# Second unit's input between the halves of the first weight, first unit by graph and feature half, new issue lists

**Profiler page.** The page is one execution under the profiler, slowest core; times in us unless marked ns, Lnnn a source line. Parts: engine busy times, 40 slices in busy tenths (PEclk is TensorE's granted clock), DMA queues, the critical chain, the costliest instruction groups (busy, mean ns, idle before and its releaser), DMA issues.

```text
span 323.5 us, 7548 instructions; the slowest of 8 cores (320.4 to 323.5 us)
## 1 busy us (share of the span) xinstructions
PE 313.5 (97%) x2502; PEld 293.6 (91%) x2502; DVE 276.9 (86%) x759; ACT 266.1 (82%) x776; POOL 103.6 (32%) x144
## 2 busy tenths in 40 slices
...
DMA packets 5654, 10.53 MB, mean 33 GB/s; under 512 B 752, under 2 KB 1136, under 8 KB 5616
## 3 DMA queue, kind: packets, MB, share of 16 engines
...
## 4 chain that ended last, share of the span: by engine, by line
PE 69%; DVE 4%; ACT 3%; issue 2%; POOL 1%; DVEq 0%; ACTq 0%
PE bank L408 13%; PE bank L409 13%; PE bank L410 13%; PE bank L419 10%; PE bank L605 4%; PE bank L625 3%; PE bank L526 3%; PE bank L638 2%; PE bank L675 2%; PE bank L688 2%; PE bank L561 2%; PE bank L591 1%; PE bank L505 1%; ACT page L777 1%; PE bank L446 1%
## 5 line engine op out<-in xcount | busy, mean ns | idle before, releaser
L1338 POOL TENSOR_TENSOR page<-page,stat 128x512 f32<-128x512 f32 x30 | 31.7, 1057 | 69.2 <-DVE stat L1165 44.0
L838 ACT ACTIVATE page<-page,stat 128x128 f32<-128x128 f32 x128 | 49.9, 407 | 2.6 <-DVE stat L1160 2.5
L419 PE MATMUL bank<-ident,page 128*128 128x128 f32 x336 | 48.6, 274 | 1.8 <-DVE page L1022 1.6
L419 PEld LDWEIGHTS bank<-ident,page 128*128 128x128 f32 x336 | 38.3, 141 | 5.2 <-DVE page L1022 2.1
L408 PE MATMUL bank<-page_f32r,mlp_w_hi 128*128 128x256 f32 x128 | 38.7, 302 | 1.7 <-DVE page_f32r L1038 1.7
L409 PE MATMUL bank<-page_f32r,mlp_w_hi 128*128 128x256 f32 x128 | 36.5, 285 | 0.0
L410 PE MATMUL bank<-page_f32r,mlp_w_lo 128*128 128x256 f32 x128 | 36.4, 284 | 0.0
L1022 DVE TENSOR_SCALAR page<-x,stat 128x256 f32<-128x256 f32 x64 | 24.6, 428 | 10.0 <-POOL stat L1313 9.9
L1311 POOL TENSOR_TENSOR stat<-stat,eps_t 128x2 f32<-128x2 f32 x32 | 10.0, 314 | 65.4 <-DVE stat L1017 65.4
L1328 POOL TENSOR_TENSOR page<-page,stat 128x256 f32<-128x256 f32 x16 | 10.4, 647 | 59.0 <-DVE stat L1073 59.0
L408 PEld LDWEIGHTS bank<-page_f32r,mlp_w_hi 128*128 128x128 f32 x128 | 24.8, 194 | 2.7 <-DVE page_f32r L1038 2.1
...
## 6 DMA issues: line engine op xcount, KB each, us to landing
...
```

The lines of the kernel that those rows point to most:

```text
L419: last = nc.tensor.transpose(psum[:, i * P:(i + 1) * P], s, ident[:, :])
L838: last = nc.scalar.activation(z[:, h * N:(h + 1) * N], z[:, h * N:(h + 1) * N], ACT.Exp, bias=row_max(u)[:, g * HEADS + h:g * HEADS + h + ...
L1338: nc.gpsimd.tensor_tensor(z, z, spread(row_inv(u)[:, g * HEADS:(g + 1) * HEADS]), ALU.mult).then_inc(S[f"b{l}_norm"], 1)
```

**Old kernel.**

- time, median of 3 runs: 325.74 us (325.01 to 326.66)
- span of the profiled execution, slowest core (4): 323.5 us; the eight cores 320.4 to 323.5 us
- TensorE busy: 313.5 us (97%), 2502 products
- VectorE busy: 276.9 us (86%)
- ScalarE busy: 266.1 us (82%)
- GpSimd busy: 103.6 us (32%)
- granted clock, 40 slices of 8.1 us: 0.9 0.9 0.7, then 0.9 or more
- DMA: 10.53 MB; busy tenths 6 9 8 8 in the first four slices

**Computes.**

```python
h = jnp.maximum(_layernorm(x, axis=-1), 0.0)
# layer 0
out = relu(h @ mlp1_w + mlp1_b)                 # x: 128 graphs of 128 nodes, 256 features; hidden 512
residual = out
out = elu(_gat(relu(out), None, W_fc, a_fc)) + residual     # h1 = out @ W_fc, scores, softmax, att @ h1, elu
out = relu(out @ mlp2_w + mlp2_b)
residual = out
out = elu(_gat(relu(out), adj, W_hand, a_hand)) + residual
x = x + relu(out)
# layer 1: 4-head graph attention; layer 2: masked q/k/v attention; layer 3: bilinear scores q k^T by W1, W2, values by W3
```

**Patch.** SyncE issues x1 between the two halves of the first weight. The first unit is normalised with a signal for each graph, and transposed by graph; the two feature halves go to two banks (`xt`, `xt0`), are split half by half, and m1 of unit 0 takes first the one feature half for all outputs, then the other. The warming products go from 8, 4 and 7 in three calls to 6 and 3 in two. The order of the steps on every engine and the tables of pages, row pairs and banks are new.

```diff
-             dict(fold=2, xt=1, m1=2, h1=2, s1=1, p1=1, v1=2, m2=1, h2=1, s2=1, p2=1, v2=1, y0=1).items()}
+             dict(fold=2, xt=1, xt0=1, m1=2, h1=2, s1=1, p1=1, v1=2, m2=1, h2=1, s2=1, p2=1, v2=1, y0=1).items()}
...
+        def halved(u):
+            return G + u
...
                 load_x(0)
-                load_weight("w_mlp1")
+                load_weight("w_mlp1", 0)
+                load_x(1)
+                load_weight("w_mlp1", 1)
                 sp.dma_start(vectors[:, :], ins["vectors"]).then_inc(vectors_loaded, 16)
-                load_x(1)
                 load_weight("w_fc")
...
-                    for _ in range((8, 4, 7)[k]):
+                    for _ in range((6, 3)[k]):
                         nc.tensor.matmul(bank("m1", 0, 0)[:, 0:P], ident[:, :], ident[:, :], start=True, stop=True)
...
+                def xt_first(u, g):
+                    pe.wait_ge(S["axn_ready"], at(u, G, g))
+                    for c, name in enumerate(("xt", "xt0")):
+                        psum = claim(name, u) if g == 0 else bank(name, u)
+                        last = nc.tensor.transpose(psum[:, g * P:(g + 1) * P], cols(tile("axn", u), G)[:, g, c * P:(c + 1) * P], ident[:, :])
+                        if g == G - 1:
+                            last.then_inc(J[name].full, 1)
+
+                def m1_first(u, c):
+                    pe.wait_ge(*taken(("xt", "xt0")[c], u))
+                    need_split(u, "w_mlp1", c)
+                    for j in range(2):
+                        psum = claim("m1", u, j) if c == 0 else bank("m1", u, j)
+                        for i in range(2):
+                            last = three(psum[:, i * T:(i + 1) * T], both(mlp1_w, ALL, c, slice((2 * j + i) * P, (2 * j + i + 1) * P)),
+                                         both(halves("ain", u), ALL, c, ALL), (c, i) == (0, 0), (c, i) == (FC - 1, 1))
+                        if c == FC - 1:
+                            last.then_inc(J["m1"].full, 1)
+
                 def xt(u):
-                    pe.wait_ge(S["axn_ready"], at(u, 1, 0))
-                    if u == 0:
-                        pe.wait_ge(ident_ready, 2)
+                    pe.wait_ge(S["axn_ready"], halved(u))
...
-                warm(0, 0); warm(0, 1); xt(0); warm(0, 2); m1(0, 0); m1(0, 1); xt(1); m1(1, 0); m1(1, 1); h1(0, 0); xt(2); h1(0, 1); h1(1, 0)
+                warm(0, 0); xt_first(0, 0); xt_first(0, 1); warm(0, 1); m1_first(0, 0); xt(1); m1_first(0, 1); m1(1, 0); m1(1, 1); h1(0, 0)
+                h1(0, 1); h1(1, 0); xt(2); xt(3); s1(0); h1(1, 1); m1(2, 0); p(0, 0); m1(2, 1); v1(0, 0); xt(4); v1(0, 1); s1(1); m1(3, 0)
...
+                def xt_hi_first(u, c):
+                    name = ("xt", "xt0")[c]
+                    act.wait_ge(*full(name, u))
+                    if c == 0:
+                        room(act, "ain", u, 0)
+                    nc.scalar.activation(tile("ain", u, 0)[:, c * T:(c + 1) * T], bank(name, u)[:, 0:T], ACT.Relu).then_inc(S["a_hi_ready"], 1)
...
-                weight_hi(0, 0); weight_hi(0, 1); xt_hi(0); weight_hi(0, 2); weight_hi(0, 3); weight_hi(0, 4); m1(0, 0); m1_hi(0, 0); xt_hi(1)
-                m1(0, 1); weight_hi(0, 5); m1_hi(0, 1); m1(1, 0); m1_hi(1, 0); weight_hi(0, 6); m1(1, 1); m1_hi(1, 1); h1(0, 0); xt_hi(2)
+                weight_hi(0, 0); xt_hi_first(0, 0); xt_hi_first(0, 1); weight_hi(0, 1); xt_hi(1); weight_hi(0, 2); m1(0, 0); m1(0, 1); m1_hi(0, 0)
+                m1_hi(0, 1); weight_hi(0, 3); weight_hi(0, 4); weight_hi(0, 5); m1(1, 0); m1(1, 1); m1_hi(1, 0); m1_hi(1, 1); h1(0, 0)
...
+                def a_normalise_first(u):
+                    dve.wait_ge(S["a_rstd"], at(u, 1, 0))
+                    room(dve, "axn", u)
+                    for g in range(G):
+                        nc.vector.tensor_scalar(cols(tile("axn", u), G)[:, g, :], x[u][:, g, :], mv(u)[:, g, 0:1], rs(u)[:, g:g + 1],
+                                                ALU.subtract, ALU.mult).then_inc(S["axn_ready"], 1)
...
+                def xt_lo_first(u, c):
+                    name = ("xt", "xt0")[c]
+                    dve.wait_ge(S["a_hi_ready"], c + 1)
+                    if c == 0:
+                        room(dve, "ain", u, 1)
+                    r = slice(c * T, (c + 1) * T)
+                    nc.vector.scalar_tensor_tensor(out=tile("ain", u, 1)[:, r], in0=bank(name, u)[:, 0:T], scalar=0.0, in1=tile("ain", u, 0)[:, r],
+                                                   op0=ALU.max, op1=ALU.subtract).then_inc(J[name].taken, 1)
...
-                zero_folds(0); row_consts(0); a_stats(0); a_normalise(0); weight_lo(0, 0); xt_lo(0); weight_lo(0, 1); a_stats(1); a_normalise(1)
-                weight_lo(0, 2); weight_lo(0, 3); xt_lo(1); m1_lo(0, 0); a_stats(2); m1_lo(0, 1); weight_lo(0, 4); a_normalise(2); m1_lo(1, 0)
-                weight_lo(0, 5); a_stats(3); weight_lo(0, 6); m1_lo(1, 1); xt_lo(2); dots(0, 0, 0); a_normalise(3); a_stats(4); dots(0, 0, 1)
+                zero_folds(0); row_consts(0); a_stats(0); weight_lo(0, 0); a_normalise_first(0); a_stats(1); xt_lo_first(0, 0); xt_lo_first(0, 1)
+                a_normalise(1); weight_lo(0, 1); xt_lo(1); weight_lo(0, 2); m1_lo(0, 0); m1_lo(0, 1); weight_lo(0, 3); weight_lo(0, 4)
+                weight_lo(0, 5); a_stats(2); m1_lo(1, 0); a_stats(3); m1_lo(1, 1); dots(0, 0, 0); dots(0, 0, 1); a_normalise(2); a_normalise(3)
...
-                y_c(4); p_c(6); y_c(5); p_c(7); y_c(6); y_c(7)
+                h_c(7); y_c(4); y_c(5); p_c(7); y_c(6); y_c(7)
```

More of the change, by code:

```diff
@@ L16 @@
 BANK_JOBS = (
[22 rows of a table removed]
[20 rows of a table added]
 )
 PAGE_TILES = (
[53 rows of a table removed]
[53 rows of a table added]
 )
 ROW_PAIRS = (
-    "brow:0:0 brow:2:0 brow:4:0 brow:6:0",
-    "brow:1:0 brow:3:0 brow:5:0 brow:7:0",
+    "brow:3:0 brow:6:0 brow:7:0",
+    "brow:0:0 brow:1:0 brow:2:0 brow:4:0 brow:5:0",
 )
@@ L292, in ends @@
                 "w": lambda: [(w_split, u + 1)], "f": lambda: [(J["fold"].taken, u + 1)], "adj": lambda: [(consts_ready, 2)],
-                "axn": lambda: [full("xt", u)], "ain": lambda: [full("m1", u, 1)], "o1": lambda: [(S["out1_split"], at(u, 2, k))],
+                "axn": lambda: [full("xt" if u else "xt0", u)], "ain": lambda: [full("m1", u, 1)], "o1": lambda: [(S["out1_split"], at(u, 2, k))],
                 "amid": lambda: [full("h1", u, 1)], "bmid": lambda: [full("m2", u)], "ah": lambda: [full("v1", u, 1)],
@@ L346, in load_x, with load_weight @@
                     sp.dma_start(flat(x[u]), ins["x"][u]).then_inc(x_loaded[u], 16)
-                def load_weight(name):
+                def load_weight(name, chunk=None):
                     for i, (n, w, cs) in enumerate(w_parts):
-                        if n == name:
+                        if n == name and chunk in (None, cs.start):
                             step = w[0].shape[2]
@@ L715, in _ @@
-                y_c(4); p_c(6); y_c(5); p_c(7); y_c(6); y_c(7)
+                warm(0, 0); xt_first(0, 0); xt_first(0, 1); warm(0, 1); m1_first(0, 0); xt(1); m1_first(0, 1); m1(1, 0); m1(1, 1); h1(0, 0)
+                h1(0, 1); h1(1, 0); xt(2); xt(3); s1(0); h1(1, 1); m1(2, 0); p(0, 0); m1(2, 1); v1(0, 0); xt(4); v1(0, 1); s1(1); m1(3, 0)
+                fold(0, 0); m1(3, 1); h1(2, 0); p(1, 0); m2(0, 0); v1(1, 0); m2(0, 1); h1(2, 1); h2(0); v1(1, 1); h1(3, 0); s2(0); xt(5); h1(3, 1)
+                s1(2); p(0, 1); m2(1, 0); v2(0); m2(1, 1); s1(3); m1(4, 0); p(2, 0); y0(0); xt(6); h2(1); p(3, 0); v1(2, 0); v1(2, 1); v1(3, 0)
@@ new lines, in _ @@
+                bx(0, 1); v1(3, 1); s2(1); m1(4, 1); f_l1(0); nodes(0, 1); p(1, 1); m2(2, 0); v2(1); m2(2, 1); s_l1(0, 0); s_l1(0, 1); h1(4, 0)
+                h1(4, 1); y0(1); h2(2); m1(5, 0); m1(5, 1); bx(1, 1); m2(3, 0); bp(0, 1, 0); bp(0, 1, 1); m2(3, 1); s1(4); s2(2); f_l1(1); v_l1(0)
+                h1(5, 0); xt(7); m1(6, 0); h2(3); p(4, 0); s_l1(1, 0); bx(0, 2); m1(6, 1); s_l1(1, 1); p(2, 1); v1(4, 0); v2(2); v1(4, 1)
+                qk(0, "2k"); qk(0, "2q"); s2(3); nodes(1, 1); y0(2); s_l2(0); h1(5, 1); bp(1, 1, 0); bp(1, 1, 1); p(3, 1); nodes(0, 2); v_l1(1)
@@ new lines, in _ @@
+                bx(2, 1); v2(3); s1(5); m1(7, 0); bp(0, 2, 0); fold(0, 1); m1(7, 1); f_l1(2); bx(1, 2); bp(0, 2, 1); nodes(2, 1); y0(3); v_l2(0)
+                qk(1, "2k"); s_l1(2, 0); s_l1(2, 1); qk(1, "2q"); m2(4, 0); p(5, 0); m2(4, 1); bx(3, 1); v1(5, 0); s_l2(1); v1(5, 1); f_l1(3)
+                y_l2(0); h1(6, 0); h2(4); bp(2, 1, 0); bp(2, 1, 1); nodes(1, 2); s_l1(3, 0); v_l1(2); s2(4); nodes(3, 1); h1(6, 1); h1(7, 0)
+                p(4, 1); bx(2, 2); s_l1(3, 1); s1(6); bp(1, 2, 0); v2(4); qk(2, "2k"); qk(2, "2q"); bp(3, 1, 0); y0(4); bp(1, 2, 1); m2(5, 0)
@@ new lines, in _ @@
+                s_l2(2); m2(5, 1); bx(4, 1); p(6, 0); nodes(2, 2); v_l2(1); x_c(0); f_l1(4); bp(3, 1, 1); h2(5); v_l1(3); v1(6, 0); v1(6, 1); g_c(0)
```

(106 more changed lines are left out.)

126 lines of the change are left out of this document (14 added, 112 removed), and 148 rows, old and new, of tables (BANK_JOBS, PAGE_TILES).

**After the run.** New time over old: 1.0465, so slower.

| | before | after |
|---|---|---|
| time, median | 325.79 us (325.01 to 326.66) | 340.83 us (340.39 to 341.66) |
| ratio | | 1.0465, 95% interval 1.0438 to 1.0492 |
| span of the profiled execution | 323.5 us | 338.7 us |
| TensorE busy | 313.5 us | 317.1 us |
| VectorE busy | 276.9 us | 292.2 us |

The change made the kernel 15.0 us slower. TensorE was idle for 323.5 - 313.5 = 10.0 us and is now idle for 338.7 - 317.1 = 21.6 us; the other 3.6 us of the longer span stand in its busy time, although it does 2482 products instead of 2502. VectorE's busy time grew by 15.3 us for practically the same instructions (760 against 759), and its idle time did not move (46.6 and 46.5 us).

A forecast was written before the change was run, and what follows sets the result against it. It took nearly gapless TensorE work behind the start as the bound. Closed waits of 3.1 us plus a clock dip of 1.7 us, at most 4.8 us, less about 1.4 us, gave 322.3 us, range 320.3 to 325.2.

The forecast's parts named there:

- Step 1: At the start, TensorE's waits of 1.43 and 1.69 us for the second unit's normalised x and split input close: 3.1 us.
- the sum: Gains at the start: closed waits 3.1 us and clock dip 1.7 us, at most 4.8 us, less about 1.4 us.
- Step 2: From 17.0 to 20.6 us, the granted clock of 0.53 most likely goes with the closed waits: 1.7 us.
- the warning: Fewer warming products leave longer idle time before the transposes, so the clock may drop once more there; no size given.
- Step 3: Behind the start TensorE works almost without gaps, so whatever is won there, at most 4.8 us, should reach the end.
- the fourth x: The fourth unit's x, ahead of an operand of h1(1, 0) in VectorE's list, may be held by DMA; within 1.4 us.
- two other delays: Second weight half later with 0.63 us conversion on ScalarE; first fc products wait for such conversions; within the 1.4 us.
- Step 4: Behind the start, the new lists cost nothing in the expected time; the sum has no term for them.
- slower case: New lists open gaps of some 6 us behind the start, in the middle or tail: 327.5 us; slower 0.08.
- Step 5: In the tail, with 4.42 us of work in 8.5 us, the chain stays unchanged.

**Why the prediction was wrong.**

The prediction was 322.3 us, range 320.3 to 325.2; the kernel took 340.8 us, 15.0 us more than before.

**The main cause** is that in the new lists VectorE's operations with two SBUF operands, and its tensor_scalars, run at the same time as GpSimd's wide operations, and are held up by them (wide: on 256 or 512 elements per partition). In the kernel before this lengthened VectorE's operations by 3.9 us in all, and in the changed one by 19.5 us, while VectorE's busy time grew from 276.9 to 292.2 us. With GpSimd's softmax multiplications and bias addition replaced in both kernels by powers (pow) of a few elements, of about the same length (which leaves out the normalisation and the bias), the changed kernel took 328.6 us and the kernel before 326.6 us: of the 15.0 us, 13.0 us go. With longer pows, each at least as long in the mean as the operation that it replaced, the changed kernel took 328.7 us; so it is the hold on VectorE and not GpSimd's length. The normalise operation shows where it reaches TensorE: its mean went from 428 to 554 ns, and the transposes that wait for it stood still for 5.4 us, against 0.4 us with the pows in place.

**Step 1, the two waits of TensorE at the start close: right.** They were 1.43 and 1.69 us and are gone, and the first fc product begins at 17.48 us instead of 20.70 us, 3.2 us earlier on the slowest core, where the sum had 3.4 us in all.

**Step 2, the clock dip behind those waits goes as well: right for the changed kernel, and the warning came true.** The piece from 17.0 to 20.6 us, which had a granted clock of 0.53, has 1.00. The possible loss with fewer warming products was named and not priced: TensorE stood idle for 2.55 us before the first transposes, and the products up to 12 us follow each other by 0.21 us instead of 0.12 us; from 8.0 to 12.5 us it does 23 products where it did 35. But it was not the start alone that took the dip away: with it in front of the old lists five of the eight cores had one later, on the slowest core a granted clock of 0.83 from 30 to 40 us.

**Step 3, "whatever is won here should reach the end": wrong, and the first step that failed.** It took TensorE's nearly gapless trace as a property of the work, when it was one of the order. The start alone, in front of the old lists and tables, took 325.1 us, 0.9978 of the time before, with an interval (0.9953 to 1.0004) that includes no change at all. Its first fc product began 5.0 us earlier, and then TensorE waited 1.99 us for the third unit's normalise and 2.15 us for the dots, VectorE waited 1.66 us for an x from DMA, and a granted clock of 0.83 over 10 us cost about 1.7 us, as much as the dip that should have gone. The prediction had named the fourth x as something DMA may hold, within 1.4 us for that and two other delays.

**Step 4, the new lists are neutral: wrong, and the costly one.** The prediction's sum had no term for them. Its slower case had 6 us of gaps in all and 327.5 us; TensorE's idle time grew by 11.6 us, to 21.6 us, in spite of the 3 us won at the start, and the time ended at 340.8 us. It was judged against TensorE's 97% alone. VectorE, at 86%, can be held up by GpSimd, which no share of busy time shows, and it feeds nearly every product through the normalise and the splits. The sign could be read in the diff: 53 of the 56 reciprocals in VectorE's list release a wide operation on GpSimd, and 8 of them were directly followed by a step with two SBUF operands or a tensor_scalar (the small tensor_scalar within another reciprocal's step not counted), against 15 in the new list.

**Step 5, the tail is unchanged: right.** The last 43.5 us hold 39.03 us of TensorE work before and 39.41 us after.

**What stays open.** With the pows in place the changed kernel still took 2.0 us more than the kernel before, in spite of a start that is 3.2 us ahead at the first fc product; whether that is the order, the page tables or the warming was not separated. Nor did a mend by hand work: putting 13 reciprocals behind the steps in question took the stretch to 14.2 us but the time to 342.5 us, as TensorE then waited 7.7 us for GpSimd's multiplications; bringing other steps forward at 10 of them took it to 16.1 us but the time to 345.2 us, partly by a granted clock of 0.50 over 4 us behind a gap in TensorE's work. The hold-up is shown as the cause by taking it away, not by an order that avoids it.
